# First layer norm: each engine's opening waits narrowed to the constants it uses, first token tile loaded in two halves, its norm placed ahead of the second tile's statistics

**Profile.** One profiled execution on the slowest core, in us unless ns is written; L12 is line 12 of the kernel. 1 busy time (PEld: TensorE's weight loads), 2 busy tenths in 40 slices (PEclk: granted clock), 3 DMA queues, 4 the chain that ended last, 5 costly groups with the idle time before them and its releaser, 6 DMA issues.

```text
span 2427.7 us, 37729 instructions; the slowest of 8 cores (2409.1 to 2427.7 us)
## 1 busy us (share of the span) xinstructions
PE 2350.1 (97%) x14720; PEld 1225.6 (50%) x14720; DVE 915.2 (38%) x1608; ACT 575.8 (24%) x749; POOL 92.0 (4%) x192
## 2 busy tenths in 40 slices
PE   4999999999999999999999899999999999999998
PEld 2444444444444444678777744444444444444443
DVE  7334465645555570555555366111110111001134
ACT  3000221212121101577677633110011101000002
POOL 1000000000000000100000000010000000000000
PEclk9999999999999999999999999999999999999999
DMA  9983422223232134944241643484434444344445
GB/s 234 177 110 80 135 87 92 85 75 98 66 96 83 44 83 115 227 121 126 90 123 71 158 136 108 80 146 72 85 70 79 78 70 87 74 88 75 78 87 208
DMA packets 95228, 254.57 MB, mean 105 GB/s; under 512 B 9040, under 2 KB 58320, under 8 KB 82640
## 3 DMA queue, kind: packets, MB, share of 16 engines
q0 software_dynamic: 24768, 102.77, 24.6%
q1 hardware_dynamic: 70288, 149.39, 19.9%
HBM read 300.23 MB, written 54.66 MB: 146 GB/s over the span
## 4 chain that ended last, share of the span: by engine, by line
PE 86%; DVE 5%; DMA 4%; SPq 2%; issue 2%; ACT 1%; DVEq 0%; ACTq 0%
PE psA L452 8%; PE psB L452 7%; PE psD L464 7%; PE psC L464 7%; PE psE L479 4%; PE psE L597 3%; PE psD L603 3%; PE psE L603 3%; PE psA L603 3%; PE psA L597 3%; PE psB L597 3%; PE psC L597 3%; PE psB L603 3%; PE psA L612 3%; PE psE L612 3%; PE psB L612 3%
## 5 line engine op out<-in xcount | busy, mean ns | idle before, releaser
L452 PE MATMUL psA<-lnT,wk_sb 128*128 128x512 bf16 x1024 | 235.3, 386 | 9.4 <-ACT lnT L656 5.9
L464 PE MATMUL psC<-wv_sb,lnT 128*128 128x512 bf16 x1024 | 233.1, 381 | 4.3 <-ACT vout L664 4.3
L464 PE MATMUL psD<-wv_sb,lnT 128*128 128x512 bf16 x1024 | 233.1, 381 | 3.0 <-ACT vout L664 3.0
L452 PE MATMUL psB<-lnT,wk_sb 128*128 128x512 bf16 x1024 | 229.5, 379 | 0.0
L452 PEld LDWEIGHTS psA<-lnT,wk_sb 128*128 128x128 bf16 x1024 | 101.2, 99 | 134.3 <-issue 17.9
L672 ACT ACTIVATE esb<-psB 128x1024 bf16<-128x1024 f32 x144 | 147.2, 1022 | 63.9 <-PE psB L493 63.7
L464 PEld LDWEIGHTS psC<-wv_sb,lnT 128*128 128x128 bf16 x1024 | 100.0, 98 | 123.6 <-issue 7.2
L464 PEld LDWEIGHTS psD<-wv_sb,lnT 128*128 128x128 bf16 x1024 | 100.2, 98 | 122.9 <-issue 5.8
L452 PEld LDWEIGHTS psB<-lnT,wk_sb 128*128 128x128 bf16 x1024 | 100.1, 98 | 120.3
L672 ACT ACTIVATE esb<-psA 128x1024 bf16<-128x1024 f32 x144 | 147.2, 1022 | 44.0 <-PE psA L493 43.6
L479 PE MATMUL psE<-lnq,wq_sb 128*128 128x512 bf16 x480 | 129.7, 381 | 1.1 <-ACT vout L664 1.1
(11 more groups left out here) (160 smaller groups left out, 2898.1 us busy)
## 6 DMA issues: line engine op xcount, KB each, us to landing
xt<-xk SPq DMA_DIRECT2D x24, 1024.0 KB, 6.0
gsb<-wg POOLq DMA_DIRECT2D x44, 512.0 KB, 7.0
usb<-wu POOLq DMA_DIRECT2D x44, 512.0 KB, 9.1
dsb<-wd POOLq DMA_DIRECT2D x44, 512.0 KB, 5.8
vsb<-v_scr SPq DMA_DIRECT2D x8, 2064.0 KB, 16.6
k_scr<-kout SPq DMA_DIRECT2D x128, 128.0 KB, 2.1
ksb<-k_scr SPq DMA_DIRECT2D x16, 1024.0 KB, 6.2
v_scr<-vout SPq DMA_DIRECT2D x117, 129.0 KB, 3.0
```

Of the source, the lines that this page charges most:

```text
L452: mm = pe.matmul(bank[ku % 4], wk_sb[:, i, dc, :], lnT[s % 2][:, dc, :], start=dc == 0, stop=dc == DC - 1)
L464: mm = pe.matmul(bank[4 + vu % 2], lnT[s % 2][:, dc, 128 * j:128 * (j + 1)], wv_sb[:, q, dc, :], start=dc == 0, stop=dc == DC - 1)
```

**Old kernel.**

- time, median of three runs: 2427.92 us (2420.33 to 2430.08)
- the profiled execution's own time: 2429.27 us
- its span, slowest core (spans of all cores): 2427.7 us (2409.1 to 2427.7)
- TensorE busy in the span: 2350.1 us (97%)
- VectorE / ScalarE / GpSimd busy: 38% / 24% / 4%
- data moved: 254.57 MB, mean 105 GB/s
- first 60 us: DMA share, rate: 9 tenths in almost every fortieth, mean 234 GB/s
- TensorE busy from 0 to 36.40 us / from 36.40 to 58.90 us: 7.46 us / 20.08 us
- TensorE busy from 58.90 to 100.00 us: 41.06 us of 41.10

**Task.**

```python
x = x + _layernorm(_L0_attn_ref(_layernorm(x), Wq, Wk, Wv, Wo))      # causal, with rotary positions
x = x + _layernorm(_L0_ffn_ref(_layernorm(x), gate_w, up_w, down_w, gate_s, up_s, down_s))
# attention: softmax(q k^T / sqrt(128)) v, then Wo
# ffn: g = (h @ gate_w.T) * gate_s; u = (h @ up_w.T) * up_s; ((silu(g) * u) @ down_w.T) * down_s
```

**Change tried.** The load of token tile xs0 is cut into two halves of 1024 columns with a semaphore each, and the statistics of the tile's first two 512-column chunks wait for the first half only, those of the last two for the second. The two halves, xs1 and xs2 are queued first, then the identity, then xs3 to xs7, then gs, us and the mask. TensorE's opening wait is for the identity alone; ScalarE's waits for gs and us move to the feed-forward part, and its wait for the ones written into vx to the first V copy; VectorE's wait for gs and us moves to the feed-forward part. In STEPS the norm of tile 0 comes ahead of the statistics of tile 1.

```diff
--- before.py
+++ after.py
@@ -151,6 +151,8 @@
         scales_ld = sem("scales_ld")
         v_own = sem("v_own")
         g_own = sem("g_own")
+        x0_ld = [sem(f"x0_ld{i}") for i in range(2)]
+        ident_ld = sem("ident_ld")
         xs_ld = [sem(f"xs_ld{i}") for i in range(8)]
         xt_ld = [sem(f"xt_ld{i}") for i in range(2)]
         vx_st = sem("vx_st")
@@ -236,7 +238,7 @@
 
 
 
-        STEPS = [("S", 0, 0), ("S", 0, 1), ("N", 0, 0)]
+        STEPS = [("S", 0, 0), ("N", 0, 0), ("S", 0, 1)]
         for t in range(2, 6):
             STEPS += [("S", 0, t), ("N", 0, t - 1), ("T", 0, t - 2)]
         STEPS += [("K", 0, 0), ("S", 0, 6), ("N", 0, 5), ("T", 0, 4),
@@ -279,14 +281,18 @@
 
             @block.sync
             def _(sp):
-                sp.dma_start(out=xs[0][:], in_=xk_h[0]).then_inc(xs_ld[0], 16)
+                for c in range(2):
+                    cols = slice(1024 * c, 1024 * (c + 1))
+                    sp.dma_start(out=xs[0][:, cols], in_=xk_h[0][:, cols]).then_inc(x0_ld[c], 16)
+
+                for i in range(1, 3):
+                    sp.dma_start(out=xs[i][:], in_=xk_h[i]).then_inc(xs_ld[i], 16)
+                sp.dma_start(out=ident[:], in_=ident_h).then_inc(ident_ld, 16)
+                for i in range(3, 8):
+                    sp.dma_start(out=xs[i][:], in_=xk_h[i]).then_inc(xs_ld[i], 16)
                 sp.dma_start(out=gs_sb[:], in_=gs_h).then_inc(scales_ld, 16)
                 sp.dma_start(out=us_sb[:], in_=us_h).then_inc(scales_ld, 16)
-                sp.dma_start(out=ident[:], in_=ident_h).then_inc(scales_ld, 16)
                 sp.dma_start(out=mask_sb[:], in_=mask_h).then_inc(mask_ld, 16)
-
-                for i in range(1, 8):
-                    sp.dma_start(out=xs[i][:], in_=xk_h[i]).then_inc(xs_ld[i], 16)
                 for i in range(2):
                     sp.dma_start(out=tab[i][:], in_=rope_h[i]).then_inc(tab_ld[i], 16)
                 ku = vu = 0
@@ -422,8 +428,7 @@
 
             @block.tensor
             def _(pe):
-                pe.wait_ge(mask_ld, 16)
-                pe.wait_ge(scales_ld, 48)
+                pe.wait_ge(ident_ld, 16)
 
                 ku = vu = 0
                 for kind, s, i in STEPS:
@@ -633,8 +638,6 @@
             @block.scalar
             def _(act):
                 act.wait_ge(ones_set, 1)
-                act.wait_ge(vx_ones, NVX)
-                act.wait_ge(scales_ld, 48)
 
                 vu = 0
                 for kind, s, i in STEPS:
@@ -656,6 +659,8 @@
                             act.copy(lnT[s % 2][:, fs, 128 * j:128 * (j + 1)], rows).then_inc(ln_cp, 1)
                     if kind == "V":
                         act.wait_ge(v_mm, vu + 1)
+                        if vu == 0:
+                            act.wait_ge(vx_ones, NVX)
                         if vu == NVX:
                             act.wait_ge(vout_ones, 4)
                         if vu >= NVX + 4:
@@ -688,6 +693,7 @@
                                  bank[O_BANK[t % 2][2 + half]].bitcast(BF16).rearrange("p (f c) -> p f c", f=8)
                                  ).then_inc(h2_cp, 1)
 
+                act.wait_ge(scales_ld, 32)
                 for n, (ib, nt) in enumerate(UNITS):
                     act.wait_ge(g_mm, n + 1)
                     if n >= 4:
@@ -707,7 +713,6 @@
             @block.vector
             def _(dve):
                 own = Chain(dve, v_own)
-                dve.wait_ge(scales_ld, 48)
 
                 def rotate(ps, table, out, read, done, n):
 
@@ -724,11 +729,13 @@
                 for kind, s, i in STEPS:
                     x = xs[i] if i < 8 else xt[i % 2]
                     if kind == "S":
-                        if i < 8:
+                        if 1 <= i < 8:
                             dve.wait_ge(xs_ld[i], 16)
-                        else:
+                        elif i >= 8:
                             dve.wait_ge(xt_ld[i % 2], 16 * ((i - 8) // 2 + 1))
                         for c in range(4):
+                            if i == 0 and c % 2 == 0:
+                                dve.wait_ge(x0_ld[c // 2], 16)
                             st = dve.bn_stats(bst[i % 2][:, c, :], x[:, 512 * c:512 * (c + 1)])
                         own.step(st)
                         dve.bn_aggr(mv[i % 2][:], bst[i % 2][:]).then_inc(x_var, 1)
@@ -831,6 +838,7 @@
                     dve.tensor_scalar(h2k[:], x2t[:], mv[1][:, 0:1], rs[1][:, 0:1], ALU.subtract, ALU.mult
                                       ).then_inc(h2_tok, 1)
 
+                dve.wait_ge(scales_ld, 32)
                 for n, (ib, nt) in enumerate(UNITS):
                     if (ib, nt) == (32, 0):
                         dve.wait_ge(x2_st, 16 * 8)
```

**Forecast.** The prediction took TensorE to bound nearly the whole span, with the change acting only in the opening, where TensorE waits for VectorE's statistics and norms. A first K group about 2 us earlier counted as 1 to 2 us: 2426 us, range 2419 to 2432.

**Effect.** New time over old: 1.0029, so close to no change.

The change made the kernel slower: 2431.27 us (median of 18 runs, 2425.18 us the fastest) against 2423.89 us for the kernel before in the same comparison (its 2427.92 us further up is a median of three of these runs). The ratio is 1.0029 with a 95% interval of 1.0021 to 1.0037, some 7 us. The profiled execution took 2430.39 us, its longest span is 2428.9 us, and TensorE is busy for 2348.2 us of it, as before.

What follows compares the result with a forecast made beforehand.

Steps and rivals of the forecast that it cites:

- the order is the old one: From the third statistics, near 15.4 instead of 17.54 us, order is unchanged, so the first K group starts about 2 us earlier.
- small, as was said: Whole kernel: half a per cent is 12 us; 94% for same, 3% for faster, 3% for slower.
- the spread: Whole kernel: runs of one kernel spread over 10 us, given as the reason for the range 2419 to 2432 us.
- The named way to slower: Opening: earlier weight loads take bandwidth from xs6 and xs7, VectorE falls behind, dense stretch starts some 4 us later: 2432 us.
- The gain that was counted: Opening: first K group, at 36.48 us before, starts about 2 us earlier; 1 to 2 us counted for the time.
- the sum: Opening, tile 0: first statistics end near 7.7 + 1.2 = 9.0 us instead of 12.0, half run before the second half lands.
- The idle time behind the first table load and root: Opening: tile 0's norm stands right behind table load and first root, hidden before, so VectorE idles about 2 us.
- a gain in front: At 160.85 us TensorE waits 3.50 us for VectorE's rotation; if a store's landing holds that, an earlier TensorE only waits longer.

**Why the prediction was wrong.**

**The main cause.** The kernel became 0.29% slower because the change queued the scales `gs` and `us` and the mask between the last token tile and the rope tables. The first rope table landed at 65.6 instead of 48.0 us, VectorE idled 17.57 us for it, and TensorE stood 12.57 us instead of 2.38 in front of the second block's first K group. With the order of the loads (and the narrowed waits) alone, the load in one piece and the norm in its old place, the ratio to the kernel before was still 1.0020 (1.0006 to 1.0034), with a wait of 12.2 to 14.2 us. With the constants and the identity put back to the front and the rest of the change kept it was 1.0000 (0.9986 to 1.0014), with the wait back at about 2.4 us.

**The step that failed.** The prediction said that from the third tile's statistics on "the order is the old one", and that TensorE then works through fixed K groups and transposes until it is dense. It costed the removal of the constants from the front, and put their new place, ahead of the rope tables, at nothing without a reason. The rotation of the first K group needs the first table, and the second block's first K group needs the PSUM bank (the place of TensorE's sums) that this rotation frees. The table landed at 48.0 us before, and by an estimate from the traces it could have come some 8.7 us later before TensorE, which started that K group at 58.94 us, waited for it. It came 17.6 us later, and the second block started 8.6 us later in the mean of the cores. What is moved back in a queue stands in front of something new; the row to read was the landing of the tables, and the prediction rests on none.

**The number was near by luck.** 2431.27 us lies inside the forecast 2419 to 2432 us, and a change of a third of a per cent is small, as was said. But 1 to 2 us less were forecast and some 7 us more came; the upper end was set by the spread and by a way to slower that did not happen.

**The named way to slower did not happen.** It was that earlier weight loads would hold up the seventh and eighth token tiles. Their statistics start at 35.46 and 41.23 us, after 36.26 and 42.07 before. The weight queue did bear on the outcome, at the tables behind those tiles.

**The gain that was counted was half there.** The forecast was a first K group about 2 us earlier; it came 1.1 us earlier (mean of eight cores, 36.48 to 35.34). The first statistics end at 10.5 us and not at 9.0: the sum had the whole first tile there at 7.7 us and half of its statistics done by then, but the first half alone landed at 8.0 us, and the statistics then ran in one piece of 2.50 us (so on seven of the eight cores), so the split hid nothing. Norm 0 starts at 12.94 instead of 11.3, and the third statistics at 16.96 instead of 15.4. The idle time behind the first table load and root was sized about right, 1.77 us where 2 was said. The order of the loads with the narrowed waits alone brought the same group to 34.9 us in the mean, so the split and the moved norm add nothing that these profiles show.

**Whether a gain in front would last stays open.** The prediction said that it need not, if a store's landing holds the rotation that TensorE waits for at 160.85 us. The store does hold it; this is VectorE's rotation in the kernel before:

```profile
158.61 0.69 DVE L714 TENSOR_TENSOR t<-psA,tab 128x512 f32<-128x512 f32 x1 [34.60 <-DMA k_scr<-kout]
```

With the tables ahead of the constants the second block started 1.3 us earlier than before, and the ratio was 1.0008 (0.9994 to 1.0022): the stores of the rotated K landed later, and a new wait of 4.5 to 7.8 us for a rotation came near 120 us, so no gain shows there. With the constants at the front and the rest of the change kept, the second block started 2.1 us earlier and the ratio was 1.0000 (0.9986 to 1.0014), too wide an interval to tell whether those 2.1 us were kept. For the loss the average speaks: the order of the loads alone made the mean of the core spans 8.4 us longer, so nearly all of the second block's delay reached the end.

**Why 172 KB cost 17.6 us.** At the 234 GB/s of the first 60 us before the change the bytes of `gs`, `us` and the mask would take 0.7 us. But the two queues go through the DMA engines row by row in turns: between 41 and 57 us SyncE's queue sent 275 packets and the weight queue 274, with 0.13 against 2.57 MB. A row of 176 bytes then costs as much as the weight row next to it. With the rows of Wv cut from 16 to 4 KB and the loads in SyncE's queue left as they were, `us` took 4.6 us instead of 12.6 and the first table landed at 57.7 us. Before the change the same rows passed in the first 10 us, ahead of the first weight load at 16.92 us, and each landed 5.5 to 6.4 us after its issue.

The Trainium skill has a rule on this: "DMA: Bandwidth & Descriptors", section "Queues, rings and completion order", says that each DMA engine goes round between the queues that have work and changes over only at the end of a packet, typically of 9 to 17 descriptors. The turns agree with the equal counts, 275 and 274. That many short rows to a turn do not: the eight rows of `us` to an engine would then have gone through beside one weight row of 1.56 us, and they took 12.6 us. Here the measurement decides.

**What to carry to other kernels.**

When a load is moved in a queue, list what now stands behind it, and how much later each of those may come before the engine that bounds the kernel waits for it. Here the table's first use came 1.2 us after its landing, but some 8.7 us of delay would have cost TensorE nothing, and 17.6 us did. Load short-rowed constants before the queue has to share the DMA engines with another one, which cost nothing measurable here, and count them in rows, not in bytes. Behind the tables they stood in front of the K stores, which came later, and no gain showed; far behind, after the K and V stage, `gs` and `us` were tried in a single execution, which settles no time.

**What the runs showed of the hardware.**

Two queues on the same DMA engines sent nearly equal numbers of packets from 41 to 57 us, whatever their sizes: 275 and 274 with the change, 230 and 239 before it, 584 and 580 with the weight rows cut to 4 KB. So the throughput of one queue depends on the row length of the other: the first 22 KB load needed 4 us beside rows of 8 KB in the mean, and the next, of the same shape, 12.6 us, most of it beside 16 KB rows, or 4.6 us beside the rows of 4 KB.

The long wait also had a price behind it, a small one: the granted clock of the first matmuls after it. The kernel after, by stretches (us from the start; busy time of each engine, then the clock as a share of full speed, DMA share and GB/s):

```profile
67.80:72.00 4.20, 4.13 (x10) 1.50 (x11) 3.69 (x6) 0.00 (x0) 0.00 (x0) 0.50 1.14 251
72.00:77.90 5.90, 5.90 (x24) 2.50 (x23) 5.29 (x8) 0.00 (x0) 0.00 (x0) 0.84 1.04 197
77.90:84.00 6.10, 6.10 (x30) 2.77 (x29) 0.00 (x0) 0.00 (x0) 0.00 (x0) 1.00 0.98 172
```

After 12.57 us of waiting it was granted 0.50, the lower of its two levels (1.2 of 2.4 GHz), and then full speed; the 32 matmuls took 10.01 us, where 32 at full speed take 7.07. But before the change the same 32 took 8.62 us after a wait of only 2.38 us, with 0.61 granted from 58.9 to 63 us. Over the eight cores they took 7.1 to 8.8 us before and 8.8 to 10.0 us after, so the longer wait cost about 1 us more.
